# Router combination weights on GpSimd, and VectorE's weighting of the LoRA rows placed behind the softmax scaling

**Trace summary.** One profiled execution on the slowest core, in us unless ns is written; L12 is line 12 of the kernel. 1 busy time (PEld: TensorE's weight loads), 2 busy tenths in 40 slices (PEclk: granted clock), 3 DMA queues, 4 the chain that ended last, 5 costly groups with the idle time before them and its releaser, 6 DMA issues.

```text
span 409.6 us, 13654 instructions
## 1 busy us (share of the span) xinstructions
PE 384.5 (94%) x5270; PEld 329.9 (81%) x5270; DVE 301.7 (74%) x814; ACT 217.0 (53%) x692; POOL 126.4 (31%) x262
## 2 busy tenths in 40 slices
PE   5899999999999999999999999999998999998974
PEld 4678888888778888888888888778886888887862
DVE  7277689587877678867887677877679758798671
ACT  2245474564555456555655564555455555565442
POOL 1312432222433214342434132433215342322332
PEclk9999999999999999999999999999999999998965
DMA  8522612112121212021122112110011101111110
GB/s 292 161 81 62 166 17 64 39 31 54 30 63 53 51 20 65 19 68 48 20 72 55 32 47 62 29 26 15 16 18 26 29 13 18 19 33 18 32 29 24
DMA packets 49337, 20.67 MB, mean 50 GB/s; under 512 B 41262, under 2 KB 45713, under 8 KB 49274
## 3 DMA queue, kind: packets, MB, share of 16 engines
q1 hardware_dynamic: 45242, 9.64, 11.5%
q10 hardware_dynamic: 4032, 10.16, 8.0%
HBM read 12.57 MB, written 2.41 MB: 37 GB/s over the span
## 4 chain that ended last, share of the span: by engine, by line
PE 79%; DVE 11%; ACT 4%; issue 4%; DMA 1%; POOL 1%; POOLq 0%; DVEq 0%; ACTq 0%
PE ps L460 11%; PE ps L532 9%; PE ps L559 8%; PE ps L544 6%; PE ps L570 6%; PE ps L581 5%; PE ps L509 4%; PE ps L513 4%; PE ps L511 4%; PE ps L582 3%; PE ps L489 3%; DVE mx L847 2%; PE ps L495 2%; PE ps L602 2%; DVE psum L873 2%
## 5 line engine op out<-in xcount | busy, mean ns | idle before, releaser
L847 DVE TENSOR_REDUCE mx<-ps 113x12 f32<-113x588 f32 x64 | 49.0, 766 | 35.7 <-PE ps L532 35.7
L742 ACT COPY pt<-ps 113x339 f32<-113x339 f32 x128 | 50.5, 445 | 44.6 <-PE ps L559 43.8
L873 DVE TENSOR_REDUCE psum<-probs 113x12 f32<-113x588 f32 x64 | 48.4, 756 | 27.7 <-ACT probs L728 27.5
L415 POOL TENSOR_SCALAR shift<-mv,rstd 128x1 f32<-128x1 f32 (+1 forms) x50 | 15.6, 312 | 156.2 <-ACT rstd L777 156.2
L460 PE MATMUL ps<-tokw,xs 128*128 128x192 f32 (+1 forms) x300 | 56.2, 339 | 4.0 <-DMA tokw<-in_tokw 4.0
L559 PE MATMUL ps<-const,probs 113*113 113x113 f32 x384 | 51.7, 272 | 6.3 <-DVE probs L882 4.7
L460 PEld LDWEIGHTS ps<-tokw,xs 128*128 128x128 f32 (+1 forms) x300 | 49.4, 193 | 7.6 <-DMA xs<-in_x 3.9
L559 PEld LDWEIGHTS ps<-const,probs 113*113 113x113 f32 x384 | 45.9, 184 | 11.3 <-issue 10.8
L404 POOL TENSOR_SCALAR kbd<-k,const 64x294 f32<-64x294 f32 x64 | 34.1, 542 | 66.6 <-ACT q L721 66.6
L882 DVE TENSOR_TENSOR probs<-probs,rsum 113x588 f32<-113x588 f32 x64 | 49.6, 774 | 2.2
L854 DVE TENSOR_TENSOR probs<-ps,mx 113x588 f32<-113x588 f32 x64 | 49.4, 772 | 2.2
(11 more groups left out here) (91 smaller groups left out, 790.6 us busy)
## 6 DMA issues: line engine op xcount, KB each, us to landing
xs<-in_x ACTq DMA_DIRECT2D x24, 384.0 KB, 3.4
vbd<-vrow SPq DMA_DIRECT2D x160, 18.4 KB
out<-o SPq DMA_DIRECT2D x24, 96.0 KB, 1.7
tokw<-in_tokw ACTq DMA_DIRECT2D x3, 192.0 KB, 3.6
w<-in_w SPq DMA_DIRECT2D x1, 472.5 KB, 4.3
xs<-in_x SPq DMA_DIRECT2D x3, 128.0 KB, 3.4
add<-in_add SPq DMA_DIRECT2D x1, 361.5 KB, 7.8
p<-in_p SPq DMA_DIRECT2D x2, 145.5 KB
```

The lines of the kernel that those rows point to most:

```text
L742: nc.scalar.copy(pt[n % 2][:, 3 * half:3 * half + 3, :].rearrange("p g i -> p (g i)"), ps[0:PP, 2 + half, 0:3 * PP]).then_inc(pt_ready[hal ...
L847: nc.vector.tensor_reduce(mx[:].rearrange("p (b h) -> p b h", b=2), score_view, AX.X, ALU.max).then_inc(mx_ready, 1)
L873: nc.vector.tensor_reduce(psum[:].rearrange("p (b h) -> p b h", b=2), probs_view(n), AX.X, ALU.add).then_inc(sum_ready, 1)
```

**Old kernel.**

- median of 3 runs: 412.2 us (411.71 to 413.34)
- profiled execution, its own time: 411.41 us
- span of the profiled execution: 409.6 us
- TensorE busy: 384.5 us, 94%
- TensorE weight loads: 329.9 us, 81%
- VectorE busy: 301.7 us, 74%
- ScalarE busy: 217.0 us, 53%
- GpSimd busy: 126.4 us, 31%
- mean granted TensorE clock: 0.976
- chain that ended last: TensorE 79%, VectorE 11%, ScalarE 4%, issue 4%

**Computes.**

```python
probs = softmax(xf @ Wg.T + bg)               # 8 experts
top_w, top_idx = top_k(probs, 2)
combine = zeros(t, 8).at[arange(t)[:, None], top_idx].add(top_w)
h = einsum('td,erd->ter', xf, A) + ba         # rank 16
hw = h * combine[:, :, None]
delta = (einsum('ter,eor->to', hw, Bm) + combine @ bb) * SCALING
qkv = xf @ Wqkv.T + bqkv + delta
```

**Modification.** GpSimd makes the combination weights in five operations with its own semaphore. VectorE keeps the router's maximum, the reciprocal, the top-8 and the index search in their place. Its multiplication of the LoRA rows stands behind the scaling of the probabilities. GpSimd's part is put at the head of its slot.

```diff
+            def combine_weights(b):
+                nonlocal upper
+                k = tokens(b)
+                pool.wait_ge(*moved_k)
+                pool.wait_ge(idx_ready, b + 1)
+                nc.gpsimd.tensor_scalar(en[0:k], ex[0:k], resum[0:k, 0:1], LORA_SCALE, ALU.mult, ALU.mult)
+                nc.gpsimd.tensor_scalar(pick0[0:k], iota8[0:k], idx8[0:k, 0:1], 1.0, ALU.is_equal, ALU.mult)
+                nc.gpsimd.tensor_scalar(pick1[0:k], iota8[0:k], idx8[0:k, 1:2], 1.0, ALU.is_equal, ALU.mult
+                                        ).then_inc(pool_router, 1)
+                pool.wait_ge(pool_router, 3 * b + 1)
+                nc.gpsimd.tensor_tensor(pick0[0:k], pick0[0:k], pick1[0:k], ALU.add).then_inc(pool_router, 1)
+                pool.wait_ge(pool_router, 3 * b + 2)
+                if b > 0:
+                    pool.wait_ge(hwtr_done, b)
+                nc.gpsimd.tensor_tensor(comb[0:k, 1:1 + NE], pick0[0:k], en[0:k], ALU.mult).then_inc(pool_router, 1)
+                pool.wait_ge(pool_router, 3 * b + 3)
+                upper = pool_router, 3 * b + 3
...
             for n in range(SLOTS):
+                for b in routers(n):
+                    combine_weights(b)
                 for b in out1(n):
                     normalise(L1, b, h[0:tokens(b), b, :])
...
                 nc.vector.max(top8[0:k], ex[0:k]).then_inc(router_step, 1)
-                dve.wait_ge(router_step, 4 * b + 1)
-                nc.vector.tensor_scalar(en[0:k], ex[0:k], resum[0:k, 0:1], LORA_SCALE, ALU.mult, ALU.mult)
-                nc.vector.max_index(idx8[0:k], top8[0:k], ex[0:k]).then_inc(router_step, 1)
-                dve.wait_ge(router_step, 4 * b + 2)
-                nc.vector.scalar_tensor_tensor(out=pick0[0:k], in0=iota8[0:k], scalar=idx8[0:k, 0:1], in1=en[0:k],
-                                               op0=ALU.is_equal, op1=ALU.mult)
-                nc.vector.scalar_tensor_tensor(out=pick1[0:k], in0=iota8[0:k], scalar=idx8[0:k, 1:2], in1=en[0:k],
-                                               op0=ALU.is_equal, op1=ALU.mult).then_inc(router_step, 1)
-                dve.wait_ge(router_step, 4 * b + 3)
-                nc.vector.tensor_tensor(comb[0:k, 1:1 + NE], pick0[0:k], pick1[0:k], ALU.add).then_inc(router_step, 1)
-                dve.wait_ge(router_step, 4 * b + 4)
+                dve.wait_ge(router_step, b + 1)
+                nc.vector.max_index(idx8[0:k], top8[0:k], ex[0:k]).then_inc(idx_ready, 1)
+
+            def weigh_hidden(b):
+                k = tokens(b)
+                dve.wait_ge(pool_router, 3 * b + 3)
                 nc.vector.tensor_tensor(
                     hw[0:k].rearrange("p (e r) -> p e r", e=NE),
                     ps[0:k, 7, 0:ER].rearrange("p (e r) -> p e r", e=NE),
...
                     scale_probs(n)
+                for b in routers(n):
+                    weigh_hidden(b)
                 for b in out2(n):
                     ln_stats(L2, b)
```

More of the change, by code:

```diff
@@ L302, in build @@
         router_step = sem("router_step")
+        pool_router = sem("pool_router")
+        idx_ready = sem("idx_ready")
         hw_ready = sem("hw_ready")
```

**Predicted.** The prediction took TensorE, busy 94% of the span, as the bound: about 5 us from blocks already waiting plus 3 us from blocks with little slack, less some 3 us coming back, gave +5 us, 417.2 us, range 412.8 to 421.5.

**Effect.** The kernel now needs 6.2% more time.

The changed kernel takes 437.28 us (median of 10 runs, 434.39 to 443.42), the kernel before 412.04 us beside it. The ratio is 1.0616, 95% interval 1.057 to 1.0663: 25 us slower. The profiled execution of the changed kernel is one of the slower ones, 443.17 us with a granted clock of 0.943 where most others had 0.947 to 0.960, so its clock loss is somewhat too large for the median.

What follows compares the result with a forecast made beforehand.

Steps and rivals of the forecast that it cites:

- Direction and mechanism: When weighted LoRA rows reach TensorE's transposes, ahead of the next slot's scores, decides the outcome; slower by over 0.5%: chance 0.74.
- The delay of a block: In the slot at 216 to 222 us, the weighted rows and so TensorE's transposes come about 1.0 us later.
- The four blocks that already waited: Blocks of 25 where TensorE already waited for the rows, 3.6 us in all: lose 1.0 to 1.6 us each, about 5 us.
- The blocks with little slack: Another four or so blocks, whose slack before TensorE's transposes is less than the delay, lose 0.7 us each, 3 us.
- the one that the prediction quoted: Block in the slot at 216 to 222 us: rows end at 220.11, TensorE's transpose starts at 220.16.
- What was to come back: Some 3 us return as TensorE's waits for the softmax scaling shrink and later slots absorb part of the delay.
- the sum: Total of the expected losses and gains over the kernel: +5 us, 417.2 us.

**Why the prediction was wrong.**

The measured outcome is 25 us slower, and its main cause is this: the weighted LoRA rows reach TensorE about 1.4 us later, because their multiplication now stands behind VectorE's sums and scaling of the probabilities. TensorE has no other work left ahead of its two transposes of the rows in half of the blocks, and the waits there are paid in full and, over the whole kernel, about once more through the clock. When TensorE's transposes of these rows (with ScalarE's copies of them) stood a slot later in 18 of the 25 blocks, with everything else as changed, the kernel took 414.8 us instead of 437.3 us.

- **Direction and mechanism: right.** The prediction said that the change pays or costs through when the rows reach TensorE's transposes, which stand ahead of the next scores. Moving the multiplication behind the scaling, and nothing else, made 445.0 us, with GpSimd not involved.
- **The delay of a block: the size in the stated range, the account right in 7 of 25 blocks.** It was put at 1.0 us, with the scaling of the probabilities 1.1 us sooner and the rows right behind it, and up to half a microsecond more where a GpSimd operation is caught beside the scaling. It was 1.2 to 1.8 us in all but the last block. In 7 blocks it went as said: in one of their slots, the rows end 5.12 us after VectorE starts on the maximum of the scores (before 3.70 us), 1.42 us later, and GpSimd's addition took 0.78 us beside the scaling, where it takes 0.20 us away from it. The Trainium skill, "SBUF — State Buffer", section "SBUF: two separate sides", says that VectorE and GpSimd share one pair of ports, and that a VectorE operation with two SBUF inputs locks it for its whole duration against a GpSimd operation that reads SBUF: the addition began 0.06 us after the scaling and ended 0.06 us after it, so the trace agrees. In 17 of the other 18 the scaling came only 0.2 to 0.9 us sooner (in the last block it came later): with less to do, VectorE waited for ScalarE's exponentials instead. That the forecast for single blocks still held is in part luck, as this wait and the contention delay the rows by about the same.
- **The four blocks that already waited: right.** 5 us were forecast; they went from 3.6 to 9.1 us in all (0.80 to 2.21, 0.79 to 2.22, 0.79 to 2.21 and 1.22 to 2.45), 5.5 us more.
- **The blocks with little slack: the step that failed first.** "Another four or so" were to lose 0.7 us each, 3 us. There were nine, and they lost 10.4 us: about twice as many, at 1.2 us each. In the trace of before, TensorE began the transposes within 0.25 us of the rows' end in seven blocks that show no wait of their own, among them the one that the prediction quoted, with 0.05 us between; two more had 0.8 and 1.1 us. The other 12 had 1.3 to 2.9 us, and none of them waits over 0.1 us after the change. A list of waits shows who is late, not who is just in time.
- **What was to come back: small.** 3 us were credited. TensorE's waits for the scaled probabilities fell by 1.8 us (4.7 to 2.9 us). VectorE's busy time fell by 15.4 us, but its waits for ScalarE's exponentials rose from 27.5 to 45.1 us (to 37.5 us with TensorE's transposes a slot later).
- **The clock: missing from the sum, and half of the loss.** The sum held stall time alone. TensorE's granted clock fell from 0.976 to 0.943, which is 15.4 us more withheld (9.8 us before, 25.2 us after), its busy time grew by 16.5 us for the same work, and filling the waits with products that nobody reads gave back 12.7 of the 25.2 us (424.6 us against 437.3 us). The trace of before had the sign: after the one wait of 1.22 us, which ended at 373.75 us, the clock of 376 to 384 us was 0.79:

```profile
373.75 0.28 PE L610 MATMUL ps<-const,comb 128*9 128x128 f32 x1 [1.22 <-DVE hw L927]
```

```profile
376.00:384.00 8.00, 8.00 (x91) 7.61 (x90) 6.13 (x20) 4.12 (x13) 1.76 (x4) 0.79 0.13 28
```

The Trainium skill, "TensorE: Matmul & The Clock Gate", section "What's actually happening", says that the throttled clock, 1.2 GHz, is the default state and that activity releases it, and names idleness as what brings it back. The trace agrees with the level, 1.2 GHz for some 7 us from the end of the wait at 285.61 us; but here the low clock met an engine that had paused for 2.22 us and was at work again, busy in all of 288 to 292 us at 1.2 GHz. Where page and measurement differ, the measurement decides.

GpSimd's part costs through the same wait and is no separate cause: with its chain in use and the multiplication in the old place, ahead of the sums, the kernel took 426.4 us: VectorE stood 40.5 us waiting for GpSimd, and TensorE waited 11.9 us for the rows. With the multiplication between the sums and the scaling it took 424.2 us. With VectorE making the weights as before and only the multiplication behind the scaling, GpSimd out of it, it took 445.0 us. Once TensorE no longer waits for the rows, the changed lists of GpSimd and VectorE cost nothing that can be told from the kernel before with the same move (414.8 against 416.2 us). They gain nothing either: both are 0.9% above the kernel before.

**What to carry to other kernels.**

Before work is moved to a later place, measure for every block the time between the end of the producer and the start of the consumer on the limiting engine: here 11 of the 25 were within 0.25 us or late already, and a delay of 1.4 us was paid there nearly in full. Ask also what the relieved engine waits for next: here part of VectorE's freed time went into waiting for ScalarE's exponentials. Relieving an engine at 74% gained nothing here, as the result that the 94% engine takes first came later for it. Where the consumer is TensorE, count its clock too (here it doubled the price of the stalls), and try the consumer's own order first: moving the transposes one slot took back 22.5 of 25.2 us.

**What the runs showed of the hardware.**

TensorE's granted clock fell to 1.2 GHz in a kernel that kept it 91% busy, after single waits of 1.2 to 2.5 us. Of the 12 waits of 0.98 us or more for the rows in the changed kernel's trace, 7 were followed within 4 us by a stretch below full clock; waits of equal length differed: after 1.37 us at 174.71 us the clock of 176 to 184 us was 0.79, after 1.36 us at 237.27 us it stayed at 1.00, and so it did after 2.21 us at 337.63 us. What decides between them is open; no run varied it. A kernel with 55 useless products in these waits was 12.7 us faster than the one without.

VectorE's scaling (two operands in SBUF) held up a GpSimd addition of 128x8 in all 7 slots in which the addition began beside it: 0.78 us each, ending 0.06 us after the scaling, against 0.20 us in the other 18 slots.
